# A four-link selective-scan kernel: the next link's front moved ahead of half a down projection, skip rows and high halves moved to GpSimd, four slots for decoded states, rows turned back to back

**Profile.** The page is one execution under the profiler, slowest core; times in us unless marked ns, Lnnn a source line. Parts: engine busy times, 40 slices in busy tenths (PEclk is TensorE's granted clock), DMA queues, the critical chain, the costliest instruction groups (busy, mean ns, idle before and its releaser), DMA issues.

```text
span 1202.3 us, 13963 instructions
## 1 busy us (share of the span) xinstructions
PE 1015.1 (84%) x4476; PEld 496.2 (41%) x4477; DVE 821.6 (68%) x1046; ACT 614.5 (51%) x868; POOL 539.4 (45%) x283
## 2 busy tenths in 40 slices
PE   4466567799999999999999999983897999999960
PEld 1121122444443544444444433541344666666630
DVE  5899998889998689998678998263453222222253
ACT  3654435677765568673748764342353433334320
POOL 0366650478871348891157785127101111111255
PEclk8688888599999799999799999996998999999985
DMA  5355531354322454432245341386874222222358
GB/s 176 143 196 197 177 126 58 115 192 131 131 79 64 140 192 141 140 105 79 99 139 174 126 139 54 137 259 104 204 279 155 86 75 84 87 87 79 101 179 279
DMA packets 57710, 165.58 MB, mean 138 GB/s; under 512 B 8803, under 2 KB 9328, under 8 KB 56640
## 3 DMA queue, kind: packets, MB, share of 16 engines
q1 hardware_dynamic: 50928, 146.35, 37.0%
q0 software_dynamic: 6736, 18.66, 5.6%
HBM read 134.28 MB, written 37.00 MB: 142 GB/s over the span
## 4 chain that ended last, share of the span: by engine, by line
PE 61%; DVE 18%; issue 7%; ACT 6%; DMA 5%; POOL 2%; DVEq 0%; POOLq 0%; SPq 0%; ACTq 0%
PE ps_gu L682 12%; PE acc L806 12%; PE acc L623 11%; PE acc L704 8%; PE ps_gu L831 6%; DVE land L1286 5%; DVE land L1275 4%; DVE land L1296 2%; DMA wup<-up_split 2%; DVE land L1200 2%; PE ps L644 2%; DVE w L1296 2%; PE ps_gu L592 2%; POOL land L1705 2%; PE ps L794 1%
## 5 line engine op out<-in xcount | busy, mean ns | idle before, releaser
L1648 POOL TENSOR_TENSOR land<-land 128x1024 f32<-128x1024 f32 x124 | 372.2, 3008 | 215.0 <-DVE land L1260 100.9
L682 PE MATMUL ps_gu<-xh,wup 128*128 128x512 f16 x704 | 221.2, 384 | 39.3 <-DMA wup<-up_split 23.3
L1286 DVE TENSOR_TENSOR_SCAN land<-ps,land 128x512 f32<-128x512 f32 x192 | 223.4, 1203 | 0.4
L623 PE MATMUL acc<-w,ident 128*128 128x512 f32 x384 | 186.5, 609 | 8.6 <-DVE w L1296 8.6
L971 ACT ACTIVATE ps<-land,amat 128x512 f32<-128x512 f32 x192 | 129.7, 688 | 109.0 <-DVE land L1286 108.6
L806 PE MATMUL acc<-land,wup 128*128 x936 | 154.7, 316 | 0.0
L1690 POOL DMA_INDIRECT xst<-x_dram,listed x39 | 37.5, 962 | 241.2 <-PE ps L794 209.9
L682 PE MATMUL ps_gu<-xl,wup 128*128 128x512 f16 x352 | 135.1, 384 | 0.0
L1296 DVE TENSOR_TENSOR w<-land 128x1024 f32<-128x1024 f32 x96 | 129.5, 1349 | 5.9 <-PE acc L623 4.4
L623 PE MATMUL acc<-land,ident 128*128 128x512 f32 x128 | 81.3, 775 | 59.3 <-DVE land L1296 59.3
L682 PEld LDWEIGHTS ps_gu<-xh,wup 128*128 128x128 f16 x704 | 69.5, 99 | 147.2 <-issue 50.4
(11 more groups left out here) (189 smaller groups left out, 1528.9 us busy)
## 6 DMA issues: line engine op xcount, KB each, us to landing
land<-bc_dram SPq DMA_DIRECT2D x32, 1024.0 KB, 5.7
wup<-up_split SPq DMA_DIRECT2D x44, 512.0 KB, 3.5
y_dram<-wdown SPq DMA_DIRECT2D x39, 256.0 KB, 2.0
w<-w_raw SPq DMA_DIRECT2D x11, 768.0 KB, 5.4
wdown<-down_split SPq DMA_DIRECT2D x32, 256.0 KB, 2.8
w<-x_up SPq DMA_DIRECT2D x10, 704.0 KB, 4.9
y_dram<-w_raw SPq DMA_DIRECT2D x24, 256.0 KB, 3.8
up_split<-wup SPq DMA_DIRECT2D x11, 512.0 KB, 2.6
```

The costliest lines, as they stand in the source:

```text
L623: last = pe.matmul(acc[:, e, :], ident[:], slots[:, e % 2, n, :], start=False, stop=(n == 1 and u >= SL - ET), skip_group_check=True)
L682: last = pe.matmul(bank[:], wup[:, slot, at:at + P], rhs[:, k, :], start=(n == 0), stop=(n == UPS // 2 - 1), skip_group_check=True)
L1286: ve.tensor_tensor_scan(st[:, e % 2, n, :], ps[n], dbu[:, e % 2, n, :], 0.0, ALU.mult, ALU.add).then_inc(s["scan_n"], 1)
L1648: pool.tensor_tensor(dbu[:, e % 2, :, :], du[:, e:e + 1, :].broadcast_to([P, 2, L]), bc[:, t % 2, 0:2, :], ALU.mult).then_inc(s["dbu_ready ...
```

**Timings so far.**

- median of 3 runs: 1202.3 us (1198.43 to 1207.03)
- profiled execution: 1204.12 us, its span 1202.3 us
- granted TensorE clock over the span: 0.911 of full speed
- busy over the span: PE 1015.1, DVE 821.6, ACT 614.5, POOL 539.4 us
- chain that ended last: PE 61%, DVE 18%, issue 7%, ACT 6%, DMA 5%, POOL 2%

**Computes.**

```python
# L0_xattn: B = 4, L = 512, DI = 512, 16 states, in_proj of ctx (width 256)
x = einsum('ed,bld->bel', in_proj_w, ctx)                      # in projection
u = silu(conv4(x) + conv_b)                                    # depthwise, 4 taps
x_dbl = einsum('ke,bel->bkl', x_proj_w, u)                     # dt_lo (16 rows), B (16), C (16)
delta = softplus(einsum('er,brl->bel', dt_proj_w, dt_lo) + dt_proj_b)
state = state * exp(delta_t * A) + (delta_t * u_t) * B_t       # scan over the 512 tokens
y = einsum('ben,bn->be', state, C_t) + D * u
x1 = x + tanh(g_xattn) * (y * silu(layernorm(x)))
# L0_ffn on h = layernorm(x1)
shared = (silu(h @ sh_gate.T) * (h @ sh_up.T)) @ sh_down.T     # 1408 hidden columns
experts: top 2 of 8, each silu(gate) * up @ down, 352 hidden columns, weighted
out = x1 + tanh(g_ffn) * (experts + sigmoid(h @ shared_gate.T) * shared)
```

**Modification.** At the start, the convolution's two constants have a semaphore of their own; ScalarE copies the in projection out of PSUM ahead of its other first work, and the convolution no longer waits for all constants. Between scans, only half of the fourth down chunk (two of its four row blocks) stands ahead of the x projection, and its other half, in place of a whole chunk, between the two halves of the dt projection. The skip rows (`y2 = D * u`, links 1 to 3) and the fp16 high halves (`xh`) are computed by GpSimd and no more by ScalarE; VectorE takes the row statistics ahead of the normalisation. In scans 1 to 3 the products have four slots, two of them in `tmp_c`; `finish`, which frees the accumulator, comes one unit later on VectorE. TensorE turns all four row tiles and only then adds the first products; ScalarE copies the turned rows out two tiles at a time, in units 2 and 3 instead of 2 to 5.

```diff
--- before.py
+++ after.py
@@ -248,7 +248,14 @@
         hhi = sb("hhi", [P, 2, L], F16)
         hlo = sb("hlo", [P, 2, L], F16)
 
-        prod_pe = w32[:, :, 0:2 * L].rearrange("p s (n l) -> p s n l", n=2)
+        prod_near = w32[:, :, 0:2 * L].rearrange("p s (n l) -> p s n l", n=2)
+        prod_far = tmp_c.rearrange("p (s n) l -> p s n l", s=2)
+
+        def product(bb, u):
+
+            if bb == 0:
+                return prod[:, u % 2, :, :]
+            return prod_near[:, u % 2, :, :] if u % 4 < 2 else prod_far[:, u % 2, :, :]
 
         xgt = wup[:, 0, :].rearrange("p (s n) -> p s n", s=2)
         ht = wup[:, 1, 0:4 * HP].rearrange("p (s n) -> p s n", s=2)
...
@@ -424,8 +431,10 @@
 
             sp.dma_start(win[:], win_t).then_inc(s["win_in"], 16)
             load_ctx(0)
+            sp.dma_start(cw[:], conv_w).then_inc(s["conv_in"], 16)
+            sp.dma_start(cbias[:], conv_b).then_inc(s["conv_in"], 16)
             for dst, src in (
-                 (cw[:], conv_w), (cbias[:], conv_b), (xproj[:], xproj_t), (dtw[:], dt_t),
+                (xproj[:], xproj_t), (dtw[:], dt_t),
                 (dtb[:], dt_b), (amat[:], a_log), (dhalf[:], d_skip), (rout[:], router_t), (ident[:], ident_in),
                 (ident16[:], ident16_in), (tri[:], tri_in), (steps[:], steps_in), (index[:], index_in),
                 (token[:], token_in),
@@ -609,7 +618,7 @@
                         .then_inc(s["dt_ok"], 1)
 
 
-            def y_add(bb, u, slots):
+            def y_add(bb, u):
 
                 e = u % ET
                 if u == 0:
@@ -620,7 +629,7 @@
                     pe.matmul(acc[:, e, :], ident[:], y2[:, e, :], start=True, stop=False, skip_group_check=True)
                 pe.wait_ge(s["prod_ready"], SL * bb + u + 1)
                 for n in range(2):
-                    last = pe.matmul(acc[:, e, :], ident[:], slots[:, e % 2, n, :], start=False,
+                    last = pe.matmul(acc[:, e, :], ident[:], product(bb, u)[:, n, :], start=False,
                                      stop=(n == 1 and u >= SL - ET), skip_group_check=True)
                 last.then_inc(s["y_pe"], 1)
 
@@ -690,72 +699,82 @@
                 pe.wait_ge(s["x16_ok"], ET * (b + 1))
                 pe.wait_ge(s["xl_ok"], ET * (b + 1))
 
-            def down(b, c):
+            def down(b, c, rows=range(ET)):
                 g, slot = CH * b + c, down_slot(b, c)
                 beside = b < B - 1
-                pe.wait_ge(down_in[slot], 16 * down_fills(b, c))
-                pe.wait_ge(s["hlo_done"], g + 1)
-                if c == 0:
-                    pe.wait_ge(s["yg"], ET * min(b + 2, B))
-                    after(pe, s["fin_ok"], b)
+                if 0 in rows:
+                    pe.wait_ge(down_in[slot], 16 * down_fills(b, c))
+                    pe.wait_ge(s["hlo_done"], g + 1)
+                    if c == 0:
+                        pe.wait_ge(s["yg"], ET * min(b + 2, B))
+                        after(pe, s["fin_ok"], b)
                 hi, lo = (hall[:, 0, c, :], hall[:, 1, c, :]) if beside else (hhi[:, slot, :], hlo[:, slot, :])
-                for m in range(ET):
+                for m in rows:
                     for n, (low, lhs) in enumerate(((0, hi), (1, hi), (0, lo))):
                         last = pe.matmul(acc[:, m, :], lhs[:, P * m:P * (m + 1)], down_tile(slot, low),
                                          start=(c == 0 and n == 0), stop=(c == CH - 1 and n == 2), skip_group_check=True)
-                last.then_inc(s["down_done"], 1)
+                if ET - 1 in rows:
+                    last.then_inc(s["down_done"], 1)
 
             def scanning(bb):
 
                 b = bb - 1
-                for u in range(ET):
-                    turn(b, u)
-                    y_add(bb, u, prod_pe)
+                for t in range(ET):
+                    turn(b, t)
                 opening(b)
+                y_add(bb, 0)
+                y_add(bb, 1)
                 for m in range(UPS // 2):
                     up(b, 0, m)
-                y_add(bb, ET, prod_pe)
+                y_add(bb, 2)
+                y_add(bb, 3)
                 for m in range(UPS // 2, UPS):
                     up(b, 0, m)
-                y_add(bb, ET + 1, prod_pe)
+                y_add(bb, 4)
+                y_add(bb, 5)
                 for u in range(FIRST_SLOT, SL):
                     for m in range(UPS * (CH - 1)):
                         if up_piece(m) == u:
                             up(b, 1 + m // UPS, m % UPS)
                     if u == SL - 1 and bb + 1 < B:
                         in_projection(bb + 1, (0, 1))
-                    y_add(bb, u, prod_pe)
+                    y_add(bb, u)
 
             def between(bb):
 
                 b = bb - 1
                 ahead = bb + 1 < B
-                downs = [c for c in range(CH)] if b >= 0 else []
+                quarters = [0, CH * ET if b >= 0 else 0]
 
                 def some_downs(n):
-                    for _ in range(min(n, len(downs))):
-                        down(b, downs.pop(0))
+
+                    until = min(quarters[0] + n, quarters[1])
+                    while quarters[0] < until:
+                        c, m = divmod(quarters[0], ET)
+                        rows = range(m, min(ET, m + until - quarters[0]))
+                        down(b, c, rows)
+                        quarters[0] += len(rows)
 
                 if ahead:
                     in_projection(bb + 1, (2, 3) if bb > 0 else range(ET))
-                some_downs(1)
+                some_downs(ET)
                 mean(bb)
-                some_downs(2)
+                some_downs(2 * ET)
                 variance(bb)
-                some_downs(1)
                 if ahead:
+                    some_downs(2)
                     x_projection(bb + 1)
                     dt_projection(bb + 1, (0, 1))
-                    some_downs(1)
+                    some_downs(2)
                     dt_projection(bb + 1, (2, 3))
                     router(bb)
-                    some_downs(CH)
+                    some_downs(CH * ET)
                 else:
-                    some_downs(2)
+                    some_downs(3 * ET)
                     router(bb)
                     for t in range(ET):
                         turn(bb, t)
-                        some_downs(2)
+                        some_downs(2 * ET)
 
             def prefix():
 
@@ -856,7 +875,7 @@
             x_projection(0)
             dt_projection(0, range(ET))
             for u in range(SL):
-                y_add(0, u, prod)
+                y_add(0, u)
             between(0)
             for bb in range(1, B):
                 scanning(bb)
@@ -891,6 +910,8 @@
 
             def projected(bb, tiles):
 
+                if bb > 1 and 0 in tiles:
+                    act.wait_ge(s["y_pe"], SL * bb - 1)
                 for e in tiles:
                     act.wait_ge(s["inproj"], ET * bb + e + 1)
                     act.activation(xp[:, e, :], ps_y[e % 2][:], ACT.Copy).then_inc(s["xp_ok"], 1)
@@ -1054,13 +1075,13 @@
                     act.wait_ge(y_out[slot], 16 * count)
                 act.activation(yout[:, slot, :], ps_y[slot][:], ACT.Copy).then_inc(s["y_ok"], 1)
 
+            projected(0, range(ET))
             act.wait_ge(s["consts"], NCONST)
             act.activation(amat[:], amat[:], ACT.Exp).then_inc(s["const_act"], 1)
             act.activation(gates[:, 0:2], gates[:, 0:2], ACT.Tanh).then_inc(s["const_act"], 1)
             act.wait_ge(s["const_dve"], 4)
-            act.wait_ge(s["const_dve2"], 3)
-            projected(0, range(ET))
             squash_conv(0, range(ET))
+            act.wait_ge(s["const_dve2"], 4)
             skip(0)
             split_early(0)
             x_rows(0)
@@ -1088,10 +1109,7 @@
                     squares(bb)
                     squash_conv(bb + 1, (2, 3))
                     token_rstd(bb)
-                    skip(bb + 1)
-                    x_high(bb, (0, 1))
                     x_rows(bb + 1)
-                    x_high(bb, (2, 3))
                     softplus_rows(bb + 1)
                 else:
                     squares(bb)
@@ -1102,8 +1120,8 @@
                 b = bb - 1
                 for u in range(SL):
                     decays(bb, u)
-                    if 2 <= u < 2 + ET:
-                        rows_out(b, u - 2)
+                    for tile in {2: (0, 1), 3: (2, 3)}.get(u, ()):
+                        rows_out(b, tile)
                     if u == 6:
                         router_exps(b)
                     if 6 <= u < 6 + ET:
@@ -1286,14 +1304,14 @@
                 ve.tensor_tensor_scan(st[:, e % 2, n, :], ps[n], dbu[:, e % 2, n, :],
                                       0.0, ALU.mult, ALU.add).then_inc(s["scan_n"], 1)
 
-            def readout(bb, u, slots):
+            def readout(bb, u):
                 t, e = u // ET, u % ET
                 if bb == 0:
```

(38 more changed lines are left out.)

**Predicted.** In the middle links TensorE was taken to set the pace, VectorE close behind, so only idle or lower-clock time could go. The terms 2 + 5.7 + 7 - 1, about 13.7 us off, gave 1189 us, range 1178 to 1200.

**Effect.** The kernel now needs 0.79% more time.

The changed kernel took 1213.17 us (median of 5 runs, 1206.42 to 1215.26) against 1204.07 us for the kernel before (5 runs): a ratio of 1.0079, 95% interval 1.0042 to 1.0117. It is slower by about 9 us, where 1189 us was forecast, in a range of 1178 to 1200. The profiled execution, 1206.42 us with a span of 1204.6, is the fastest of its five, so the two traces differ by less than the medians do.

A forecast was written before the change was run, and what follows sets the result against it.

The forecast's parts named there:

- the price of the turns: Third and fourth links: turning four tiles without additions between leaves TensorE waiting for ScalarE's copies, 2 to 3 us lost.
- The second link's other terms: Second link, without down chunks: ScalarE's shorter path takes 3.7 us off, the scan behind it 2 us more.
- Four slots: Scans: four product slots remove most of TensorE's 2.3 us idle per 65 us, some 3.5 us for the whole scan.
- The front ahead of the downs: Between scans: without skip rows, the dt row's wait behind a down chunk and two high halves, scan begins 5.5 us earlier.
- The last stretch: Stretch behind the last scan: loses 1 us, since GpSimd makes the high halves more slowly.
- The start: Kernel start: first projected tile ready near 9.5 us, while the convolution began at 13.09; 2 us taken off.
- one more unit would fit ahead of VectorE's wait for the accumulator: Between scans: VectorE waited 4.35 us for the accumulator; one more unit now fits ahead of that wait.
- The rival I had named: Thinly loaded TensorE's clock falls again in three links, about 6 us per fall, giving 1207 us; slower by over 1%: 0.10.

**Why the prediction was wrong.**

**The main cause.** The change makes the kernel slower because it turns the four row tiles back to back, with ScalarE copying them out two at a time. With this alone put back the kernel took 1197.5 us, 0.9944 of the kernel before; with it, 1213.2 us, 1.0079. Putting back half of it gives nothing: with only TensorE's order put back the kernel took 1213.0 us, with only ScalarE's copies 1218.4 us.

In the changed kernel TensorE turns one tile of the second link and then waits 12.65 us for ScalarE's first copy. It comes to its up matmuls 4.3 us later than before and still owes two additions, so that the rest of the link takes 114.0 us and not 108.3. VectorE can't make that up: it waited 6.25 us for the first up chunk there, and 3.42 before. With only TensorE's order put back, TensorE is on time, but ScalarE stands waiting for a turn while VectorE needs the next decays (VectorE waited 4.21 us), and VectorE is then busy 110.6 of the 116.2 us from the first up matmul to the next front. With only ScalarE's copies put back, TensorE's first addition comes so late that VectorE has no free slot and waits 7.48 us. VectorE starts unit 5 of the second link's scan 23.6 and 25.9 us after unit 0 in these two, instead of 18.5.

**The step that failed: the price of the turns.** I put it at 2 to 3 us in each of the third and fourth links and at nothing in the second, from which I took 5.7 us off instead. In the traces the second link is 9.5 us longer with the back-to-back turns than with them put back (185.7 against 176.2), the third 3.6 and the fourth 0.6. I had read the price from the third link, where TensorE comes to the turns just as the copies may begin. In the second no down chunks stand ahead: TensorE is at the turns at 218.87 us and ScalarE's first copy comes only in unit 2. Before the change TensorE waited 6.35 us there, ahead of an addition. And I counted only what TensorE lost. In the changed kernel that is what sets the second link's length, but the kernel with TensorE's order put back shows that late decays alone, stopping VectorE, cost the kernel as much.

**The second link's other terms.** I took 3.7 us off for ScalarE's shorter path and 2 us for the scan. The scan began 46.0 us after the front's first matmul, not 46.7: 0.7 us. The skip rows had run on ScalarE beside TensorE's x projection (204.31 to 206.86 us, the projection until 206.83), and the copy out of it came only 1.0 us after its end; without them ScalarE waits 2.67 us for the x projection. Taken together, the second link missed the forecast by 15.8 us (10.1 longer in place of 5.7 shorter), the third by 5.5 (2.0 longer in place of 3.5 shorter) and the fourth by 2.0.

**Four slots.** I expected 3.5 us less per scan in the third and fourth link, and some in the second, because TensorE was idle 2.3 of 65 us in the scan. Four slots alone in the kernel before took 1203.0 us against 1204.7, a ratio of 0.9965 to 1.0015: no gain that can be measured. The idle time was not a wait for slots. All 2.3 us were TensorE's up matmuls waiting for ScalarE to read a gate chunk out of PSUM, and four slots leave that wait as it was, 3.6 us from the first up matmul to the next front. VectorE's own wait for a slot, 2.2 us in the third scan, went, and its waits at the products of gate and up grew from 4.3 to 7.1 us.

**The front ahead of the downs.** I expected the third link's scan to begin 5.5 us earlier, counted from the front's first matmul. It began 52.9 us after it before (356.96 to 409.89) and 50.6 after the change (365.09 to 415.67): 2.3 us. The skip rows and high halves left ScalarE, but the next dt row still waited 1.97 us, for half a down chunk at the lower clock (2.74 us for six matmuls, where twelve had taken 4.45), and three of VectorE's four softplus operations took 0.96 to 1.64 us where they had taken 0.69, beside GpSimd's work. The Trainium skill, in "SBUF — State Buffer", section "SBUF: two separate sides", says that a VectorE operation with two inputs in SBUF and a GpSimd operation that reads SBUF exclude each other for a whole instruction. The trace agrees in kind: in the second link the softplus operation, with both inputs in SBUF, took 1.66 us beside GpSimd's subtraction and 0.68 alone. The operation behind it, with one input, went from 0.41 to as much as 1.38 us as well.

**The last stretch.** I took it to lose 1 us, because GpSimd would make the high halves more slowly. That step does not exist: in the stretch behind the fourth scan the changed kernel still makes them on ScalarE, contrary to what I wrote of the change (2.4 us for four, as before). Where GpSimd does make them, a high half took 0.57 us in the second link, as on ScalarE, and 0.73 in the third.

**What was right.** The start gave the 2 us that I took for it: the first front between scans began 1.9 us earlier. Over all traces it began at 178.99 to 181.23 us in the five kernels with the new start and at 181.29 to 183.06 in the three with the old one. The move to GpSimd pays for the contention that I hadn't counted: with it undone in the changed kernel the time rose from 1213.2 to 1223.4 us. That one more unit would fit ahead of VectorE's wait for the accumulator was right too: the 4.35 us of that wait in the third link were gone. The path from front to turns in the third link got 3.0 us shorter (356.80 to 421.04 before, 364.93 to 426.16 after), all of it idle time or time at the lower clock, as TensorE's work is the same. With the turns put back, all the rest of the change together is worth some 7 us, where my terms without the turns' price come to 18 to 20; how these 7 us divide among the start, the half chunk and the move to GpSimd was not measured.

**The rival I had named.** I had named a falling clock as the strongest way to lose. The granted clock from the second link's first turn to its first up matmul was 0.66 before, 0.53 in the changed kernel and 0.82 with the turns put back, so the rival may have a part; how many of the changed kernel's microseconds are the clock's was not separated. In the third link too the clock was lower from first turn to first up matmul, 0.80 against 0.91 before. It isn't the main cause: with only TensorE's order put back the clock in that stretch was 0.65, level with the 0.66 of before, and the kernel still took 1213.0 us, against 1202.2 for the kernel before.

The closing was 3.7 us shorter in the trace after. With the turns put back, the time from the closing's first turn to the experts was 149.5 us, against 143.9 before and 140.1 after, though that part of the code is the same after and with the turns put back; so I ascribe nothing to it.

**What to carry to other kernels.**

When two engines feed each other through one PSUM buffer, it paid here to put the producer's other work between its two uses, and to let the consumer take one tile per unit of its main work. An in-order engine that waits for the second of a pair holds up everything behind it, here the decays that VectorE needs. The two orders belong together: either put back alone gained nothing. Price a reordering in every stage where it runs, above all in the one where the engine gets there early. Before adding slots, ask of each idle stretch which semaphore ends it: here the 2.3 us that four slots were to remove were waits for another engine.

**What the runs showed that I had not expected.**

GpSimd needs about 2.2 us for a 128x512 fp32 multiplication by a column (8.66 us for four), where ScalarE took 0.64 (2.54 for four), and it slows VectorE beside it; yet the move gains some 10 us. And the reordering of the turns that costs 16 us in the changed kernel, with four slots, costs 30 us in the kernel before, with two.
